# A selective-scan kernel on eight cores: dt by ScalarE's Softplus function straight from PSUM, and the steps of the next group placed anew

**Trace summary.** One profiled execution on the slowest core, in us unless ns is written; L12 is line 12 of the kernel. 1 busy time (PEld: TensorE's weight loads), 2 busy tenths in 40 slices (PEclk: granted clock), 3 DMA queues, 4 the chain that ended last, 5 costly groups with the idle time before them and its releaser, 6 DMA issues.

```text
span 2437.7 us, 21985 instructions; the slowest of 8 cores (2424.6 to 2437.7 us)
## 1 busy us (share of the span) xinstructions
PE 1502.4 (62%) x7092; PEld 1029.3 (42%) x7092; DVE 2114.8 (87%) x1573; ACT 1543.4 (63%) x2363; POOL 1695.7 (70%) x836
## 2 busy tenths in 40 slices
PE   5001786868686868684660056676867676868655
PEld 2001354545454545454540034454545454545454
DVE  3898689989888989898789968898989898989897
ACT  2894666666666665667659936666666656565653
POOL 0003598888888888797730039897989798979895
PEclk8555897989898989897785578888888888888878
DMA  5000344544444544448530004444445444444453
GB/s 141 35 0 0 103 145 144 152 133 157 140 146 140 147 146 144 139 148 163 154 122 9 0 31 142 138 149 140 152 139 151 137 149 140 147 140 145 147 154 90
DMA packets 171164, 298.48 MB, mean 122 GB/s; under 512 B 20248, under 2 KB 38168, under 8 KB 170024
## 3 DMA queue, kind: packets, MB, share of 16 engines
q1 hardware_dynamic: 171048, 297.07, 41.7%
HBM read 287.46 MB, written 9.54 MB: 122 GB/s over the span
## 4 chain that ended last, share of the span: by engine, by line
PE 29%; DVE 28%; ACT 23%; issue 11%; POOL 5%; DMA 3%; SPq 1%; DVEq 0%; POOLq 0%; ACTq 0%
DVE psum L1570 13%; PE psum L869 7%; ACT arena L1077 6%; PE psum L762 6%; ACT psum L1249 6%; DVE arena L1431 5%; PE psum L790 4%; DVE prod L1578 3%; PE psum L817 3%; PE psum L754 2%; POOL drive L1349 2%; DVE prod L1570 2%; PE psum L862 2%; DMA arena<-x 2%; POOL xT L1366 2%
## 5 line engine op out<-in xcount | busy, mean ns | idle before, releaser
L1349 POOL TENSOR_TENSOR drive<-arena 128x1024 f32<-128x1024 f32 x512 | 1195.9, 2357 | 56.5 <-DVE psum L1570 43.0
L1570 DVE TENSOR_TENSOR_SCAN psum<-psum,drive 128x1024 f32<-128x1024 f32 x352 | 805.2, 2288 | 131.3 <-ACT psum L1249 90.3
L1249 ACT ACTIVATE psum<-arena,amat 128x512 f32<-128x512 f32 x1024 | 662.6, 683 | 290.9 <-DVE prod L1578 245.5
L869 PEld LDWEIGHTS psum<-ident,prod 128*128 128x128 f32 x4096 | 505.0, 151 | 157.8 <-issue 100.3
L869 PE MATMUL psum<-ident,prod 128*128 128x128 f32 x4096 | 536.9, 287 | 34.4 <-DVE prod L1578 34.4
L1338 POOL TENSOR_TENSOR prod<-prod,arena 128x1024 f32<-128x1024 f32 x160 | 376.9, 2356 | 139.6 <-DVE prod L1570 139.5
L1578 DVE TENSOR_TENSOR prod<-psum,arena 128x1024 f32<-128x1024 f32 x352 | 429.1, 1219 | 43.6 <-PE psum L869 21.6
L1570 DVE TENSOR_TENSOR_SCAN prod<-psum,drive 128x1024 f32<-128x1024 f32 x160 | 365.1, 2282 | 22.1 <-ACT psum L1249 19.7
L1366 POOL TENSOR_TENSOR xT<-xT,arena 128x512 f32<-128x512 f32 x32 | 39.3, 1264 | 377.2 <-DVE arena L1466 377.2
L1431 DVE CUSTOM_DVE_ANT_0 arena<-arena 128x4096 f32<-128x4096 f32 x64 | 280.8, 4422 | 11.1 <-ACT arena L1077 9.6
L1077 ACT ACTIVATE arena<-arena,nm,x1c 128x4096 f32<-128x4096 f32 x64 | 242.7, 3792 | 11.8 <-DVE num L1431 11.7
(11 more groups left out here) (151 smaller groups left out, 1737.9 us busy)
## 6 DMA issues: line engine op xcount, KB each, us to landing
arena<-bc_rows SPq DMA_DIRECT2D x1024, 256.0 KB, 3.7
arena<-x SPq DMA_DIRECT2D x32, 256.0 KB, 10.2
arena<-x_rows SPq DMA_DIRECT2D x8, 1024.0 KB, 6.4
out<-osb SPq DMA_DIRECT2D x32, 256.0 KB, 3.7
win<-win_t SPq DMA_DIRECT2D x1, 1024.0 KB, 12.7
bc_rows<-arena SPq DMA_DIRECT2D x16, 64.0 KB, 3.0
wout<-wout_t SPq DMA_DIRECT2D x1, 512.0 KB, 4.6
wx<-wxp SPq DMA_DIRECT2D x1, 256.0 KB, 9.4
```

Of the source, the lines that this page charges most:

```text
L869: last = nc.tensor.matmul(ybank[:, kk, m * P:(m + 1) * P], prod[:, w % SLOTS, kk, m * P:(m + 1) * P], ident[:], start=False, stop=(w % NS ...
L1249: nc.scalar.activation(hbank[:, w % 2, kk, :], dt_sb[:, q, k, :], ACT.Exp, scale=amat[:, k, s:s + 1]).then_inc(s_da, 1)
L1349: nc.gpsimd.tensor_tensor(drive[:, (n * PAIRS + w) % DRIVES, :, :], u_sb[:, q, 2 * half:2 * half + 2, :], b_sb[:, w % 4:w % 4 + 1, :].to_b ...
L1570: nc.vector.tensor_tensor_scan(wide(state), wide(decay), wide(drive[:, (n * PAIRS + w) % DRIVES, :, :]), 0.0, ALU.mult, ALU.add).then_inc( ...
```

**Old kernel.**

- time, median of 3 (lowest, highest): 2441.66 us (2440.26, 2465.82)
- profiled execution, its own time: 2439.49 us
- span of the slowest core (all: 2424.6 to 2437.7): 2437.7 us
- granted TensorE clock, mean by core: 0.807 to 0.812
- busy: VectorE: 2114.8 us (87%)
- busy: GpSimd: 1695.7 us (70%)
- busy: ScalarE: 1543.4 us (63%)
- busy: TensorE matmul, weight load: 1502.4 us (62%), 1029.3 us (42%)
- chain that ended last: PE 29%, DVE 28%, ACT 23%, issue 11%, POOL 5%, DMA 3%

**Computes.**

```python
x = x + _L0(_gn(x))      # attention-like gate over the 4096 tokens of an image: gate * x
x = x + _mamba_block(_gn(x), ...)

def _mamba_block(x, W_in, conv_w, conv_b, W_xproj, W_dt, b_dt, A_log, D_skip, W_out, ln_w):
    N, T, J, C = x.shape                      # 16, 64, 64, 256
    xr = jnp.transpose(x, (0, 2, 1, 3)).reshape(N * J, T, C)
    xz = jnp.einsum('btc,ec->bte', xr, W_in)
    xc, z = jnp.split(xz, 2, axis=-1)         # 512 channels each
    xp = jnp.pad(xc, ((0, 0), (D_CONV - 1, 0), (0, 0)))
    xw = jnp.stack([xp[:, k:k + T, :] for k in range(D_CONV)], axis=-1)
    xc = jax.nn.silu(jnp.einsum('btdk,dk->btd', xw, conv_w) + conv_b)
    x_dbl = jnp.einsum('btd,ed->bte', xc, W_xproj)   # dt_in (16), B (16), C (16)
    dt = jax.nn.softplus(jnp.einsum('btr,dr->btd', dt_in, W_dt) + b_dt)
    dA = jnp.exp(jnp.einsum('btd,ds->btds', dt, -jnp.exp(A_log)))
    dBu = jnp.einsum('btd,bts->btds', dt * xc, Bm)
    # over t: h = dA_t * h + dBu_t ; y_t = sum over the 16 states of h * C_t
    y = (ys + xc * D_skip) * jax.nn.silu(z)
    out = jnp.einsum('btd,cd->btc', y, W_out)
    out = out * jax.lax.rsqrt(jnp.mean(out * out, axis=-1, keepdims=True) + 1e-06) * ln_w
    return transposed_back(out) + x
```

**Patch.** dt is made by one ScalarE instruction for each block, Softplus from PSUM with the bias, into `dt_sb`; the four other ScalarE functions, the mending operations on VectorE and their semaphores go. The function's table is loaded ahead of it, and the table of Exp and Ln behind each two blocks (at half pairs 56 and 62). The last of the four convolution blocks is no longer copied with its bias and then put through Silu with the others: Silu reads it from PSUM. The output product of a token tile takes two half pairs on TensorE and not three, and VectorE adds the residual behind the product of the same pair. All steps get new places.

```diff
-XC_PE = (8, 14, 23, 32)
-CONV_PE = (10, 17, 26, 34)
-Z_PE = (24, 36, 38, 50)
-XD_PE = 46
-DT_PE = (52, 52, 58, 63)
-OUT_PE = (8, 17, 26, 40)
-XC_ACT = (12, 18, 28, 36)
-CONV_ACT = (17, 23, 33, 40)
-NORM_ACT = (4, 8)
-RT_ACT = (63, 63)
-ZSILU_ACT = 20
-SILU_ACT = 45
-Z_ACT = (28, 40, 44, 54)
-XD_ACT = 51
-SOFTPLUS_ACT = (54, 56, 56, 56, 57, 57, 58, 58, 63, 64, 65, 66, 66, 66, 66, 67)
-SOFTPLUS_DVE = (29, 29, 30, 30, 30, 31, 33, 34, 35, 36, 36, 36)
-OUT_ACT = (14, 22, 33, 46)
-SCALE_DVE = (8, 11, 17, 24)
-ADD_DVE = (9, 12, 18, 25)
-GATE_DVE = (17, 17, 0, 1)
-U_POOL = (62, 63, 14, 26)
-YG_ACT = (37, 37, 4, 4)
+XC_PE = (6, 16, 26, 36)
+CONV_PE = (10, 20, 30, 40)
+Z_PE = (14, 24, 34, 46)
+XD_PE = 48
+DT_PE = (54, 54, 60, 60)
+OUT_PE = (8, 18, 28, 38)
+XC_ACT = (8, 18, 28, 38)
+CONV_ACT = (14, 24, 34)
+NORM_ACT = (2, 2)
+RT_ACT = (58, 60)
+ZSILU_ACT = 12
+SILU_ACT = 44
+Z_ACT = (16, 26, 36, 48)
+XD_ACT = 52
+SOFTPLUS_ACT = (56, 62)
+OUT_ACT = (10, 20, 30, 40)
+OUT_DVE = (5, 10, 15, 21)
+GATE_DVE = (16, 16, 0, 0)
+U_POOL = (60, 60, 14, 26)
+YG_ACT = (35, 35, 3, 3)
...
-LAST_SCALE_DVE = (18, 21, 25, 30)
-LAST_ADD_DVE = (19, 22, 26, 31)
+LAST_OUT_DVE = (18, 21, 25, 30)
...
-LAST_ZSILU_ACT = 8
+LAST_ZSILU_ACT = 12
+LAST_YG_ACT = (37, 37, 3, 3)
...
             def output(v, n, q, proj, following):
-                i, third = part(OUT_PE if proj else LAST_OUT_PE, v, 3)
+                i, part_of = part(OUT_PE if proj else LAST_OUT_PE, v, 2)
...
-                if third < 2:
-                    for k in (2 * third, 2 * third + 1):
-                        nc.tensor.matmul(bank[:, 0:C], yg[:, yg_slot(q, k), i * P:(i + 1) * P], wout[:, k, :],
-                                         start=(k == 0), stop=(k == DK - 1))
-                else:
+                for k in (2 * part_of, 2 * part_of + 1):
+                    nc.tensor.matmul(bank[:, 0:C], yg[:, yg_slot(q, k), i * P:(i + 1) * P], wout[:, k, :],
+                                     start=(k == 0), stop=(k == DK - 1))
+                if part_of == 1:
                     for h in range(CC):
                         last = nc.tensor.transpose(...)
...
             def prologue(n, q):
...
-                exp_ln_table()
                 act.wait_ge(s_xdf, n + 1)
                 nc.scalar.activation(xd, psum[:, 0, :], ACT.Copy).then_inc(s_xdd, 1)
-                for i, part in SOFTPLUS_PARTS:
-                    softplus(n, q, i, psum[:, 1 + i, :], part)
+                for i in range(DK):
+                    softplus(n, q, i, psum[:, 1 + i, :])
+                exp_ln_table()
                 act.wait_ge(s_dt, n * DK + DK)
...
+                for half in steps(SOFTPLUS_ACT, v):
+                    for i in (2 * half, 2 * half + 1):
+                        softplus(n, q, i, pbank[:, i % 2, :])
+                    exp_ln_table()
+
+            def softplus(n, q, i, bank):
+
+                act.wait_ge(s_dtf, n * DK + (i + 1))
+                nc.scalar.activation(dt_sb[:, q, i, :], bank, ACT.Softplus, bias=bdt[:, i:i + 1]).then_inc(s_dt, 1)
...
             def silu(n, q):
-                act.wait_ge(s_cvd, n * DK + DK)
-                nc.scalar.activation(xc_sb[:, q, :, :], xc_sb[:, q, :, :], ACT.Silu).then_inc(s_silu, 1)
+                act.wait_ge(s_cvd, n * DK + DK - 1)
+                nc.scalar.activation(xc_sb[:, q, 0:DK - 1, :], xc_sb[:, q, 0:DK - 1, :], ACT.Silu)
+                act.wait_ge(s_cvf, conv_count(n) + DK)
+                nc.scalar.activation(xc_sb[:, q, DK - 1, :], pbank[:, 0, :], ACT.Silu,
+                                     bias=cb[:, DK - 1:DK]).then_inc(s_cvd, 1)
+                nc.scalar.activation(lnv[:], lnv[:], ACT.Copy).then_inc(s_silu, 1)
                 exp_ln_table()
...
-            def softplus(n, q, i, bank, part):       # on VectorE
-                if part == 0:
-                    dve.wait_ge(s_spl, n * DK + (i + 1))
-                    nc.vector.scalar_tensor_tensor(out=bank, in0=bank, scalar=-1.0, in1=dt_sb[:, q, i, :],
-                                                   op0=ALU.add, op1=ALU.subtract).then_inc(s_spr, 1)
-                elif part == 1:
-                    dve.wait_ge(s_spr, n * DK + (i + 1))
-                    nc.vector.tensor_tensor(bank, u_sb[:, q, i, :], bank, ALU.subtract).then_inc(s_sps, 1)
-                else:
-                    dve.wait_ge(s_sps, n * DK + (i + 1))
-                    nc.vector.tensor_tensor(seq(dt_sb[:, q, i, :]), raw[:, i, :, TAPS - 1:], seq(bank),
-                                            ALU.add).then_inc(s_dt, 1)
...
                     if prev:
-                        for i in steps(ADD_DVE if proj else LAST_ADD_DVE, w):
+                        for i in steps(OUT_DVE if proj else LAST_OUT_DVE, w):
+                            scale_output(i, n - 1, pbank[:, 1, :])
+                def after(w):                        # called behind the product of pair w
+                    if prev:
+                        for i in steps(OUT_DVE if proj else LAST_OUT_DVE, w):
                             add_residual(i, n - 1, pbank[:, 1, :])
```

More of the change, by code:

```diff
@@ L56 @@
 MIN_A = 1.0e-22
-XC_PE = (8, 14, 23, 32)
-CONV_PE = (10, 17, 26, 34)
-Z_PE = (24, 36, 38, 50)
-XD_PE = 46
-DT_PE = (52, 52, 58, 63)
-OUT_PE = (8, 17, 26, 40)
-XC_ACT = (12, 18, 28, 36)
-CONV_ACT = (17, 23, 33, 40)
-NORM_ACT = (4, 8)
-RT_ACT = (63, 63)
-ZSILU_ACT = 20
-SILU_ACT = 45
-Z_ACT = (28, 40, 44, 54)
-XD_ACT = 51
-SOFTPLUS_PARTS = tuple((i + j, part) for i in (0, 2) for part in range(4) for j in range(2))
-SOFTPLUS_ACT = (54, 56, 56, 56, 57, 57, 58, 58, 63, 64, 65, 66, 66, 66, 66, 67)
-SOFTPLUS = tuple((i + j, part) for i in (0, 2) for part in range(3) for j in range(2))
-SOFTPLUS_DVE = (29, 29, 30, 30, 30, 31, 33, 34, 35, 36, 36, 36)
-OUT_ACT = (14, 22, 33, 46)
-SCALE_DVE = (8, 11, 17, 24)
-ADD_DVE = (9, 12, 18, 25)
-GATE_DVE = (17, 17, 0, 1)
-U_POOL = (62, 63, 14, 26)
-YG_ACT = (37, 37, 4, 4)
+XC_PE = (6, 16, 26, 36)
[18 more added lines that the diff above has]
+YG_ACT = (35, 35, 3, 3)
 FIRST_ORDER = (1, 3, 2, 0)
@@ L386, in build @@
         s_dt = sem("dt_ready")
[L387 to L392, removed]
         s_u = sem("u_ready")
@@ L801, in output @@
                 bank = pbank[:, 1, :]
-                if third == 0:
+                if part_of == 0:
                     if i == 0:
@@ L1152, in project @@
                     nc.scalar.activation(xd, pbank[:, 0, :], ACT.Copy).then_inc(s_xdd, 1)
[L1153 to L1159, removed]
-            def softplus(n, q, i, bank, part):
-                if part == 0:
[L1166 to L1169, removed]
-                elif part == 1:
[L1171 to L1175, removed]
-                else:
-                    act.wait_ge(s_sp1, n * DK + (i + 1))
-                    nc.scalar.activation(u_sb[:, q, i, :], bank, ACT.Ln).then_inc(s_spl, 1)
+                for half in steps(SOFTPLUS_ACT, v):
[5 more added lines that the diff above has]
+                nc.scalar.activation(dt_sb[:, q, i, :], bank, ACT.Softplus, bias=bdt[:, i:i + 1]).then_inc(s_dt, 1)
             def span(g):
@@ L1253, in step @@
                     for v in (2 * w, 2 * w + 1):
-                        for k in steps(YG_ACT, v):
+                        for k in steps(YG_ACT if proj else LAST_YG_ACT, v):
                             if k < 2:
@@ L1265, in step @@
                         if outp:
-                            ahead_softplus(v + 2 * PAIRS, n, q)
                             output(v, n - 1, proj)
@@ L1550, in between @@
                     if prev:
-                        for i in steps(ADD_DVE if proj else LAST_ADD_DVE, w):
-                            add_residual(i, n - 1, pbank[:, 1, :])
[L1553 to L1559, removed]
+                        for i in steps(OUT_DVE if proj else LAST_OUT_DVE, w):
[3 more added lines that the diff above has]
+                        for i in steps(OUT_DVE if proj else LAST_OUT_DVE, w):
+                            add_residual(i, n - 1, pbank[:, 1, :])
                 for w in range(PAIRS):
@@ L1580, in step @@
                                                 ALU.mult).then_inc(s_pr, 1)
+                    after(w)
                     if following is not None:
@@ L1631, in _ @@
                     convolve(n0, j, i)
-                for i, part in SOFTPLUS:
-                    softplus(n0, 0, i, psum[:, 1 + i, :], part)
                 step(n0, 0, False, True, None)
```

**Forecast.** VectorE was taken to bound the kernel inside the groups. Gains of 114 + 41 + 18 less costs of 40 and 25 gave 108 us, so 2334 us, with 2275 to 2430 us for 8 in 10.

**Effect.** Run time went down by 9.8%.

| | before | after |
|---|---|---|
| time, median | 2445.21 us (with the runs beside those of the changed kernel; 2441.66 in the table above) | 2204.59 us (2201.68 to 2211.92) |
| ratio, 95% interval | | 0.9023 (0.8982 to 0.9063) |
| profiled execution | 2439.49 us | 2211.92 us |
| span of the slowest core | 2437.7 us | 2210.1 us |
| busy: VectorE | 2114.8 us | 2004.8 us |

The account below looks back on a forecast made before the run.

Parts of the forecast that it names:

- VectorE's operations: Inside the groups: three operations on each of four blocks leave VectorE, 8.2 us a group, 114 us over fourteen groups.
- the seam: Passage between two groups: the first scan's 2.9 us wait for a drive shrinks as dt comes earlier, up to 41 us.
- the start of a batch: Before a batch's first scan: 15.8 us from the first softplus function falls to about 7, saving 9 us twice, 18 us.
- table switches: ScalarE, each group: four table loads in two lumps of 3.9 us, each may hold VectorE 1 to 2 us; 40 us charged.
- TensorE's steps standing only one pair ahead of ScalarE's: Most had stood two pairs ahead; a late TensorE now reaches the decays through in-order ScalarE, costing 25 us.
- The strongest way to the other side: Narrower handoffs and lumps stop ScalarE and VectorE over 0.4 us in all 448 pairs, about 180 us: 2450 to 2480; slower 0.14.
- The floor: Inside a group: GpSimd's 104.9 us busy lies not far below the 111 us that would be left.

**Why the prediction fell short.**

**The measured outcome and its cause.** The kernel went from 2441.66 to 2204.59 us (ratio 0.9023, interval 0.8982 to 0.9063). The old softplus, eight functions and operations on two engines for each block, cost twice: as work on VectorE (busy 2114.8 to 2004.8 us), and as a chain that others waited for. Its ScalarE functions stood ahead of decays, and it held PSUM banks that TensorE, and ScalarE behind it, had to wait for. With the function alone in place of it the kernel took 2269.7 us (ratio 0.9302), about 70% of the gain: VectorE's busy time fell by 109 us and its idle time by 55. The new places brought the rest, 62 us of idle time, and only together with the function: with the old softplus kept and the steps nearly at their new places the kernel took 2428.39 us (0.9946). The forecast of 2334 us had the sign and the work right and had the waits wrong.

**Right, slightly large: VectorE's operations.** The forecast took 12 x 0.68 = 8.2 us a group. The busy time of a group fell from 109.1 to 102.4 us, 6.7 us. At least part of the difference is that operations issued one behind the other overlap by about 0.09 us (two of them show as 1.27 us).

**Right: the seam and the start of a batch.** The wait for the first drive of a group was 2.9 us and is 0.5: over fourteen groups 34 us, where up to 41 were forecast. From the first softplus function to the first scan it was 15.8 us and is 7.3, where 9 us less were forecast.

**The step that failed: ScalarE.** The forecast charged 40 us for table switches and 25 us for TensorE's steps standing only one pair ahead of ScalarE's. It counted nothing for the waits for ScalarE that were already there. In truth VectorE's waits for decays fell from 110.0 to 17.8 us. These two errors, 65 us charged and 92 us left out, are more than the 130 us by which the forecast was off; VectorE's operations (14 x 1.5 = 21 us) and the seams (7 us), both put too high, take some of it back. Three things were missed:

- The waits before were in the trace and had a size: 90.3 and 19.7 us in VectorE's scan rows. A change that removes 16 of ScalarE's functions a group and moves the rest needed a term for them.
- Part of them came from the old softplus. 35.8 us stood at pairs 28 and 29 of the groups, where ScalarE had its functions ahead of decays; with the function alone 1.7 us remained there, and 66.7 us of waits for decays in all. The bank that the old chain held (TensorE stood still for 11.27 us in a traced group, until VectorE had given it back, and ScalarE for 6.05 us behind it) ended in another wait, the one for the drive at the seam. The bank is also what kept the new places from paying without the function: with the steps nearly at the new places and the old softplus kept, VectorE waited 61.9 us for a norm that TensorE reached late. That TensorE stood for that bank is read from the program and from the 0.1 us between the last softplus operation and its next projection.
- A lump of table load, functions and table load (3.9 us for two Softplus blocks) does not cost "1 to 2 us" wherever it stands. There are four a group. In the changed kernel both of Softplus and that of z's Silu stand at pairs 28, 31 and 6, and the Silu of xc at 22, as before: each two pairs behind one whose product is GpSimd's (26, 29, 4, 20). The decays ahead of the lump are then released by a scan and not by a product. In the traced group of the changed kernel VectorE waited for no decays at all. With two of the lumps moved, the first Softplus to pair 29 and z's Silu to pair 10, it waited 1.51 and 1.57 us behind exactly those two, and the kernel took 2238.0 us, 33 us more. Part of these waits belongs to small functions that share the new pairs (0.7 us of a residual in the one case).

With the function alone the first Softplus stood at pair 28 already. So of the about 65 us that the places bring, the place of z's Silu is about 18 us, an estimate: 33 us in the proportion of the waits behind the two moved lumps (24.1 and 21.1 us); with the function alone 15.5 us of waits stood behind z's Silu. The rest was not taken apart by a run. The waits say where it lay: from the function alone to the changed kernel those for decays fell from 66.7 to 17.8 us, 13.5 us of it at pair 21 and 12.0 at the seam, and those for a place that TensorE has to free for the next product from 27.5 to 9.1 us.

The Trainium skill, "ScalarE: Activation LUTs", What ACT_TABLE_LOAD costs, gives about 1283 ns for the load, which the trace matches (1.28 us), and a drain of about 1380 ns on top, 2.66 us for a switch. The trace shows no such drain here, and the measurement decides: load, two Softplus, load and the next decays follow each other at 570.09, 571.38, 572.67 and 573.96 us. By that figure of the Trainium skill four more switches a group would be 10.6 us, an estimate; measured they are 5.1 us. The same section of the Trainium skill has each function running at the same rate, and here it holds: 684 ns for Softplus, 682 for Abs.

**The strongest way to the other side did not occur.** The forecast's rival had TensorE's steps, only one pair ahead of ScalarE, and the lumps stop ScalarE and VectorE in every pair, which would eat the whole gain. In the traced group ScalarE did wait for TensorE (1.57 and 2.18 us at single steps), but no wait of VectorE came from it, and over the span 17.8 us of waits for decays are left.

**The floor was named rightly and then not used.** GpSimd's 104.9 us a group were called a floor; the group came down to 105.4 us. GpSimd is busy for 103.1 of 106.2 us there, and VectorE's only listed waits are for its drives (2.0 us). Twelve more VectorE operations a group, 6.2 us of busy time, added only 5.2 us.

**Not the clock.** In the group shown TensorE's granted clock rose from 0.87 to 0.97. But in the same execution core 2 had 0.87 over six groups (380.1 to 1012.5 us), as the kernel before had over the same six (391.4 to 1117.5 us), and a group took 105.4 us there and not 121.0.

**What to carry to other kernels.**

When a change removes a chain that goes back and forth between engines, count the waits that end at the bounding engine before (here 110 us for the decays) and ask of each whether the chain is behind it; here the removed busy time was 110 of the 228 us that the span lost. Long indivisible work on an in-order engine is to be put where that engine is released early, here two pairs behind a product made elsewhere: there lumps of 3.9 to 4.8 us cost the traced group nothing, and two of them moved off it cost about 1.5 us each, in part because their new pairs held other work too. And a new placement is worth what the resources allow: 0.5% while the old chain held the banks, 3.0% once it was gone.

**What the runs showed of the hardware.**

- A table load is 1.28 us, and the function behind it starts within 0.02 us of its end.
- Softplus from PSUM with a bias for 128x512 elements takes 684 ns, about as much as Abs and Identity with a bias and the Exp of the decays with a scale for each partition (682 to 688 ns); Exp with neither, of one tile onto itself, took 629 ns.
- VectorE operations of 0.67 us, issued together, cost 0.52 us each of busy time in the filler and 0.56 in the old softplus (6.2 and 6.7 us for twelve).
